# Rebuilding a cross attention: all-heads values product, fewer and wider operations, and the residual sum moved to GpSimd

## The diff under test

`x = x + moved` is made by GpSimd, in place. The scores of eight heads lie in two banks, made by two products of 64 contracted rows each against two heads' keys; from the second tile on the mask is one row instead of a full product. VectorE subtracts each head's maximum for eight heads at once and ScalarE takes one exponential of 616 columns. The probabilities stay undivided: they are turned in overlapping blocks of 103, multiplied by block-wise values with a column of ones beside each head (so that the sum comes out of the product), divided after it and turned. The values are laid out by twelve transfers. The normalisations and half of the weights' rounding go to ScalarE; the weights' sums are made at the end of the stage before, their rounding starts earlier. `AHEAD` goes from 10 to 9, the bank of the queries serves the output projection too, and the output weights come in another order of rows.

```diff
+            sp.wait_ge(values_zero, 1)
+            sp.wait_ge(v_kept, 1)
+            source = v_ones.rearrange("k (q c r n) d -> k q c r n d", q=2, c=2, r=2)
+            for m, j, k, first, count in SEGMENTS:
+                c, n = divmod(j, 2)
+                for q in range(2):
+                    sp.dma_start(x0.values[first:first + count, 2 * q:2 * q + 2, m, j * (DK + 1):(j + 1) * (DK + 1)],
+                                 source[k:k + count, q, c, :, n]).then_inc(x0.values_in, 16)
+            sp.wait_ge(x0.values_in, 2 * len(SEGMENTS) * 16)
...
+            nc.gpsimd.memset(x0.values[:], 0.0).then_inc(values_zero, 1)
+            nc.gpsimd.memset(v_ones, 1.0).then_inc(ones_made, 1)
...
-                        nc.scalar.activation(x0.keys[r, :, g * K:(g + 1) * K],
+                        nc.scalar.activation(x0.keys[r, :, g % 2 * K:(g % 2 + 1) * K],
...
+                    nc.scalar.copy(v_ones[:, :, 0:DK], psG[0:K].rearrange("k (h n) -> k h n", h=H)).then_inc(v_kept, 1)
...
+            def weight_sums(t, p):
+                for u in range(2 * (t - SUMS_AT), 2 * (t - SUMS_AT) + 2) if t >= SUMS_AT else ():
+                    act.wait_ge(ffn_in[u // 4], 64)
+                    if u:
+                        act.wait_ge(x0.summed, u)
+                    nc.scalar.activation(ffn.ternary(1), ffn.raw(u), ACT.Abs,
+                                         accum_out=x0.sums[:, u // 4, u % 4:u % 4 + 1]).then_inc(x0.summed, 1)
+            run_stages(act, [(1, high_x), (0, high_weights), (2, square_sums), (2, context), (2, weight_sums)])
...
+GROUPS = 4
+BLOCKS = 3
+ROWS = 103
+STARTS = (0, ROWS, HC * K - ROWS)
+SEGMENTS = tuple((m, j, k, first, count) for m, j, k, first, count in (
+    (0, 0, 0, 0, K), (0, 1, 0, K, ROWS - K), (1, 1, ROWS - K, 0, 2 * K - ROWS), (1, 2, 0, 2 * K - ROWS, 2 * ROWS - 2 * K),
+    (2, 2, 2 * ROWS - 2 * K, 2 * ROWS - STARTS[2], 3 * K - 2 * ROWS), (2, 3, 0, ROWS - K, K)))
 class Context:
     def __init__(self, ph):
-        self.keys = ph.sb("keys", [P, DC, HC * K])
-        self.values = ph.sb("values", [K, H, DK])
+        self.keys = ph.sb("keys", [P, DC, 2 * K])
+        self.values = ph.sb("values", [ROWS, GROUPS, BLOCKS, HC * (DK + 1)])
+        self.values_in = ph.sem("values_in")
+        self.sums = ph.sb("sums", [P, 2, 4])
+        self.summed = ph.sem("summed")
         self.bias = ph.sb("bias", [P, 2, K], BF16)
         self.wh = ph.sb("wh", [P, 2, DC, D], BF16)
...
+        psT, psQ, psY = ps[:, 0], ps[:, 1], ps[:, 1]
...
+        psS = ps[:, 2:4, 0:HC * K]
+        psP = lambda g: ps[0:ROWS, 4 + g % 2, 0:BLOCKS * P]
+        psO = ps[:, 6:8, 0:2 * HC * (DK + 1)]
+        psO_heads = psO.rearrange("t q (n k) -> t q n k", k=DK + 1)
...
             def move(t, p):
-                freed(pool, x_moved, t)
-                nc.gpsimd.tensor_tensor(moved[:, p], q_hat[:, t], gf[:], ALU.mult).then_inc(moved_ready, 1)
+                nc.gpsimd.tensor_tensor(q_hat[:, t], q_hat[:, t], gf[:], ALU.mult).then_inc(moved_ready, 1)
+                reached(pool, moved_ready, t)
+                nc.gpsimd.tensor_tensor(x[:, t], x[:, t], q_hat[:, t], ALU.add).then_inc(x_moved, 1)
...
+                steps = [(rs[:, p, 0:1], mv[:, p, 1:2], eps[:], ALU.add),
+                         (rs[:, p, 1:2], rs[:, p, 0:1], minus_half[:, 0:1], ALU.pow),
+                         (rs[:, p, 2:3], mv[:, p, 0:1], rs[:, p, 1:2], ALU.mult),
+                         (rs[:, p, 3:4], rs[:, p, 2:3], minus_one[:], ALU.mult)]
+                for n, (to, u, v, op) in enumerate(steps):
+                    if n:
+                        reached(pool, rs_ready, t, n, 4)
+                    nc.gpsimd.tensor_tensor(to, u, v, op).then_inc(rs_ready, 1)
+            def integers_of_weights(u):
+                pool.wait_ge(clipped, u + 1)
+                nc.gpsimd.tensor_scalar(ffn.ternary(u), ffn.raw(u), -1.0, 1.0, ALU.max, ALU.mult).then_inc(w_ready, 1)
             def roots(t, p):
...
-                reached(dve, moved_ready, t)
-                nc.vector.tensor_tensor(x[:, t], x[:, t], moved[:, p], ALU.add).then_inc(x_moved, 1)
                 reached(dve, x_moved, t)
...
-            def normalise(t, p):
-                reached(dve, rstd_ready, t)
-                freed(dve, xnT_psum, t)
-                nc.vector.tensor_scalar(xn[:, p, :], x[:, t], mv[:, p, 0:1], rstd[:, p:p + 1],
-                                        ALU.subtract, ALU.mult).then_inc(xn_ready, 1)
...
-            def tops(chunks):
-                def stage(t, p):
-                    for j in chunks:
-                        reached(dve, scores, t, j + 1, DC)
-                        freed(dve, exp_ready, t, j + 1, DC)
-                        nc.vector.tensor_reduce(ntop[:, p, j * HC:(j + 1) * HC], psS(j), AX_X, ALU.max,
-                                                negate=True).then_inc(top_ready, 1)
-                return stage
-            def divide(half):
-                def stage(t, p):
-                    heads = slice(half * H // 2, (half + 1) * H // 2)
-                    reached(dve, exp_ready, t, 2 * half + 2, DC)
-                    nc.vector.reciprocal(inv[:, p, heads], total[:, p, heads]).then_inc(inv_ready, 1)
-                    reached(dve, inv_ready, t, half + 1, 2)
-                    nc.vector.tensor_tensor(probs[:, p, heads], probs[:, p, heads],
-                                            inv[:, p, heads].unsqueeze(2).to_broadcast([P, H // 2, K]),
-                                            ALU.mult).then_inc(probs_ready, 1)
-                return stage
+            def shift(q, t, p):
+                reached(dve, scores, t, q + 1, 2)
+                eight = slice(8 * q, 8 * q + 8)
+                masked = psS.rearrange("t r (n k) -> t r n k", n=HC)
+                nc.vector.tensor_reduce(top[:, p, eight].rearrange("t (r n) -> t r n", r=2), masked, AX_X,
+                                        ALU.max).then_inc(top_ready, 1)
+                reached(dve, top_ready, t, q + 1, 2)
+                freed(dve, pT_psum, t, GROUPS, GROUPS)
+                nc.vector.tensor_tensor(probs[:, p, 2 * q:2 * q + 2].rearrange("t r (n k) -> t r n k", n=HC), masked,
+                                        top[:, p, eight].rearrange("t (r n) -> t r n", r=2).unsqueeze(3)
+                                        .to_broadcast([P, 2, HC, K]), ALU.subtract).then_inc(shifted, 1)
+            def combine(t, p):
+                reached(dve, mixed, t, GROUPS, GROUPS)
+                nc.vector.reciprocal(inv[:, p].rearrange("t (q n) -> t q n", q=2), psO_heads[:, :, :, DK]).then_inc(inv_ready, 1)
+                reached(dve, inv_ready, t)
+                freed(dve, aT_psum, t, back=1)
+                nc.vector.tensor_tensor(a[:].rearrange("t (q n k) -> t q n k", q=2, k=DK), psO_heads[:, :, :, 0:DK],
+                                        inv[:, p].rearrange("t (q n) -> t q n", q=2).unsqueeze(3)
+                                        .to_broadcast([P, 2, H // 2, DK]), ALU.mult).then_inc(a_ready, 1)
             def low_a(t, p):
...
+            def clip_weights(u):
+                dve.wait_ge(scaled, u + 1)
+                nc.vector.tensor_scalar(ffn.raw(u), ffn.raw(u), -ROUND, 1.0, ALU.add, ALU.min).then_inc(clipped, 1)
...
+            run_stages(dve, [(4, combine), (3, of(1, shift)), (4, low_a), (0, statistics), (0, once(weight_sum)),
+                             (2, of(0, shift)), (4, residual), (1, low_xn), (1, once(weight_means)), (2, chunk(clip_weights)),
+                             (AHEAD, early(new_statistics)), (AHEAD, early(new_mean_and_variance)),
+                             (AHEAD + 2, early(peak)), (AHEAD + 2, early(factor))])
...
+            def normalise(t, p):
+                reached(act, rs_ready, t, 4, 4)
+                freed(act, xnT_psum, t)
+                nc.scalar.activation(xn[:, p, :], x[:, t], ACT.Identity, scale=rs[:, p, 1:2],
+                                     bias=rs[:, p, 3:4]).then_inc(xn_ready, 1)
...
-            def exponentials(chunks):
-                def stage(t, p):
-                    for j in chunks:
-                        reached(act, top_ready, t, j + 1, DC)
-                        freed(act, pT_psum, t, DC, DC)
-                        freed(act, inv_ready, t, 2, 2)
-                        for n in range(HC):
-                            h = j * HC + n
-                            e = nc.scalar.activation(probs[:, p, h], psS(j)[:, n], ACT.Exp, bias=ntop[:, p, h:h + 1],
-                                                     accum_out=total[:, p, h:h + 1])
-                        e.then_inc(exp_ready, 1)
-                return stage
+            def exponentials(q, t, p):
+                reached(act, shifted, t, q + 1, 2)
+                nc.scalar.activation(probs[:, p, 2 * q:2 * q + 2], probs[:, p, 2 * q:2 * q + 2], ACT.Exp).then_inc(exp_ready, 1)
...
+            def scale_weights(u):
+                if u == 0:
```

(206 more changed lines are left out.)

88 lines of the change are left out of this document (23 added, 65 removed).

## What the kernel has to compute

```python
x = x + _L0_attn_ref(_layernorm(x), W_q, W_k, W_v)      # Q_hat * global_feat, added to x
x = x + _L0_xattn_ref(_layernorm(x), ctx, ctx, mask, Wq, Wk, Wv, Wo)
x = x + _L0_ffn_ref(_layernorm(x), w1, b1, w2, b2)      # activations and weights quantised
...
def _L0_xattn_ref(query, key, value, mask, Wq, Wk, Wv, Wo):
    Q, K, V = proj(query, Wq, Nq), proj(key, Wk, Nk), proj(value, Wv, Nk)
    scores = jnp.einsum('bhqd,bhkd->bhqk', Q, K) / np.sqrt(D_KEY)
    scores = jnp.where(mask[:, None, None, :] == 0, NEG_INF, scores)
    scores = jnp.where(causal[None, None, :, :], NEG_INF, scores)
    out = jnp.einsum('bhqk,bhkd->bhqd', jax.nn.softmax(scores, axis=-1), V)
    return out.transpose(0, 2, 1, 3).reshape(B, Nq, D_MODEL) @ Wo
...
scale = 1.0 / jnp.clip(jnp.mean(jnp.abs(w)), 1e-05)     # weight_quant of the FFN
q = jnp.clip(jnp.round(w * scale), -1.0, 1.0) / scale
```

## The kernel as it stood

| | before |
|---|---|
| median of 3 runs | 1111.63 us (1111.58 to 1112.87) |
| the profiled execution | 1109.29 us, span 1107.5 us |
| PE busy in the span | 976.1 us (88%) |
| DVE busy | 760.2 us (69%) |
| ACT busy | 649.0 us (59%) |
| POOL busy | 364.7 us (33%) |
| granted clock, slowest core | 0.955 of full speed |

### Profiler output for the unedited kernel

One profiled execution on the slowest core, in us unless ns is written; L12 is line 12 of the kernel. 1 busy time (PEld: TensorE's weight loads), 2 busy tenths in 40 slices (PEclk: granted clock), 3 DMA queues, 4 the chain that ended last, 5 costly groups with the idle time before them and its releaser, 6 DMA issues. The chain is left out here.

```text
span 1107.5 us, 25000 instructions; the slowest of 8 cores (1100.5 to 1107.5 us)
## 1 busy us (share of the span) xinstructions
PE 976.1 (88%) x9707; PEld 656.5 (59%) x9707; DVE 760.2 (69%) x1565; ACT 649.0 (59%) x1422; POOL 364.7 (33%) x635
## 2 busy tenths in 40 slices
PE   3999985899988957988868999999999985999996
PEld 1454434666655623444437868777778764577885
DVE  4435425679999736798936888888888883556553
ACT  3334327877656727997956666766656632327663
POOL 2433432113334306688741022232232132342000
PEclk9999997999999978998998999999999996899999
DMA  8500900000000032000001000010000000614550
GB/s 263 161 2 4 301 0 1 1 2 2 1 2 2 2 112 89 1 1 1 1 17 68 2 2 3 2 40 3 2 2 3 2 2 5 212 39 145 187 167 36
DMA packets 13454, 52.24 MB, mean 47 GB/s; under 512 B 2635, under 2 KB 2891, under 8 KB 10008
## 3 DMA queue, kind: packets, MB, share of 16 engines
q1 hardware_dynamic: 12904, 47.49, 13.2%
q10 hardware_dynamic: 432, 3.15, 1.0%
HBM read 49.58 MB, written 1.05 MB: 46 GB/s over the span
## 5 line engine op out<-in xcount | busy, mean ns | idle before, releaser
L643 ACT ACTIVATE x_probs<-x_banks,x_ntop 128x77 f32<-128x77 f32 x256 | 79.2, 336 | 21.3 <-DVE x_ntop L525 21.3
L1115 PE MATMUL f_banks<-store_store,f_qhT 128*128 128x512 bf16 x256 | 59.5, 387 | 2.3 <-DVE all_x L1026 1.5
L1105 PE MATMUL f_banks<-store_first,f_qxT 128*128 128x512 bf16 x128 | 41.4, 407 | 22.6 <-ACT f_qxT L1041 22.6
L2255 DVE TENSOR_TENSOR store_store<-store_store 128x1024 bf16<-128x1024 f32 x30 | 37.2, 1240 | 27.9 <-ACT store_store L2333 27.8
L643 ACT ACTIVATION_READ_ACCUMULATOR x_probs<-x_banks,x_ntop 128x1 f32 x256 | 55.3, 216 | 0.0
L990 DVE SCALAR_TENSOR_TENSOR f_hid<-f_banks,store_scale,f_b 128x512 f32<-128x512 f32 x64 | 45.4, 746 | 13.3 <-DMA f_b<-in_b_f 8.5
L1850 PE MATMUL a_banks<-a_xh,store_wh 128*128 128x128 bf16 x512 | 50.5, 222 | 3.2 <-ACT a_v L1684 1.8
L2585 PE MATMUL l_banks<-all_x,store_store 128*128 128x256 bf16 x384 | 48.4, 277 | 4.2 <-DVE all_x L2311 3.2
L1850 PE MATMUL a_banks<-a_xl,store_wh 128*128 128x128 bf16 x512 | 50.2, 221 | 0.0
L1850 PE MATMUL a_banks<-a_xh,store_wl 128*128 128x128 bf16 x512 | 50.2, 221 | 0.0
L346 PE MATMUL a_banks<-a_wh,a_xh 128*128 128x512 bf16 x192 | 50.2, 384 | 0.0
(11 more groups left out here) (416 smaller groups left out, 2927.3 us busy)
## 6 DMA issues: line engine op xcount, KB each, us to landing
store_store<-in_w_f SPq DMA_DIRECT2D x32, 512.0 KB, 4.2
store_store<-in_w_f SPq DMA_DIRECT2D x8, 1024.0 KB, 17.4
all_x<-in_x SPq DMA_DIRECT2D x16, 256.0 KB, 3.2
store_store<-in_w_x SPq DMA_DIRECT2D x4, 1024.0 KB, 9.0
store_store<-in_w_a ACTq DMA_DIRECT2D x3, 1024.0 KB, 12.2
store_store<-in_w_x0q SPq DMA_DIRECT2D x1, 1024.0 KB, 8.2
store_store<-in_w_x0k SPq DMA_DIRECT2D x1, 1024.0 KB, 11.2
store_store<-in_w_x0v SPq DMA_DIRECT2D x1, 1024.0 KB, 12.9
```

Source lines behind the costliest of these rows:

```text
L643: e = nc.scalar.activation(probs[:, p, h], psS(j)[:, n], ACT.Exp, bias=ntop[:, p, h:h + 1], accum_out=total[:, p, h:h + 1])
L1105: mm = nc.tensor.matmul(psH(n), qxT[:, p, c, :], ffn.up(c)[:, n * D:(n + 1) * D], start=c == 0, stop=c == DC - 1)
L1115: mm = nc.tensor.matmul(psY, qhT[:, p, c, :], ffn.down(c), start=c == 0, stop=c == FC - 1)
L2255: nc.vector.tensor_tensor(wl[:, r].rearrange("p w c t -> p (w c t)"), raw[:, r], wh[:, r].rearrange("p w c t -> p (w c t)"), ALU.subtract) ...
```

## Measured

Run time went up by 4.6%.

| | before | after |
|---|---|---|
| median | 1111.61 us (1109.6 to 1112.87) | 1162.71 us (1161.1 to 1162.97) |
| ratio | | 1.0458, 95% interval 1.044 to 1.0477 |
| span of the slowest core | 1107.5 us | 1159.2 us |
| DVE / ACT busy | 760.2 / 649.0 us | 712.7 / 619.2 us |
| POOL / PE busy | 364.7 / 976.1 us | 432.6 / 999.1 us |

The change costs 51 us: slower, where faster was forecast.

What follows compares the result with a forecast made beforehand. VectorE bounds the first cross attention before, TensorE after, at 12.7 us a tile. Tiles with weights gain 5 to 6 us, the start 5 to 6: 1111.6 - 11.5 is about 1100 us, range 1085 to 1115.

Steps and rivals of the forecast that it cites:

- GpSimd ... some 5 us a tile with the roots, 7 with weights; it is early enough: First cross attention: GpSimd's second pass of 1.3 us makes some 5 us a tile, 7 with weights, early enough.
- 12.7 a tile with the waits left: First cross attention: TensorE then sets the pace, about 12.3 us of work a tile, 12.7 with waits.
- VectorE sets the pace ... eight tiles with weights gain 0.7 each: Middle of the stage: VectorE paces at 13.38 us a tile; eight tiles with weights gain 0.7 each, 5 to 6 us.
- The start gains 5 to 6: Start of the stage: weight sums moved into the stage before, where TensorE is the limit, gain 5 to 6 us.
- the gain forecast in all: Whole kernel: tiles with weights and the start together gain 11.5 us, from 1111.6 to about 1100.
- The other sizes: Stage's parts: subtraction 0.8 us, exponentials about 0.7, values product 54, turning 29; score halves and mask row save some 27.
- The strongest way to slower: Scores' row halves do not overlap, 1.3 us a tile; shared-bank handovers 0.7 more; 1120 us; slower in all 0.15.

## Review

### Why the prediction was wrong

**Main cause.** The change turned GpSimd's pass over each of eight weight chunks from addition and multiplication into maximum and multiplication, and that takes 7.08 us instead of 1.90. The long pass held up the next tile's first work and closed a ring of 17.42 us a tile. With this pass alone put back the changed kernel fell from 1162.71 to 1135.68 us, 27.0 of the 51 us. With also a new order on ScalarE, the copy of the queries and three other copies put ahead of the exponential that waits for VectorE, it took 1111.62 us, the time of before: the other 24 us. The shares depend on which comes first. The new order alone gave 10.2 us, since in the tiles with the slow pass the wait that it removes is covered, and the pass put back after it 40.9. The slow pass put into the kernel before, and nothing else of the change, made that one 1166.34 us, 4.8% more.

**Step by step.** "The two repairs" are the addition pass and the new order together. *"GpSimd ... some 5 us a tile with the roots, 7 with weights; it is early enough"*: this is the step that failed. It took 1.90 us for the new pass from the old one, across a change of operation, and it counted GpSimd's load but not its place. With the slow pass GpSimd had 10.7 us of work in a tile with weights, not 7, and even so it was busy only 11.5 of 20 us. Yet the pass stood in its order ahead of the next tile's movement and sum, VectorE waited 4.9 us a tile for that sum, and VectorE and ScalarE had to come round before the next chunk: a ring of 17.42 us a tile.

*"12.7 a tile with the waits left"*, TensorE's pace, failed by the waits. TensorE's work was sized well (12.3 us a tile forecast, 12.4 measured; with the two repairs a tile took 12.63 us, 98% of it busy), but with the addition pass alone a tile took 13.76 us. The exponential of one half, which had to wait for VectorE, stood on ScalarE ahead of the copy that TensorE wanted. TensorE waited 1.3 us a tile for it, at a granted clock of 1.00.

*"VectorE sets the pace ... eight tiles with weights gain 0.7 each"* was sized from one interval of 13.38 us. In the five tiles behind the first one the kernel before took 12.38 us each and TensorE was busy 97% of it, so nothing was to be had there: with the two repairs they took 63.15 us instead of 61.88. The last ten took 122.68 instead of 127.94 (before, then with the two repairs: PE, PEld, DVE, ACT, POOL busy, clock):

```profile
272.91:400.85 127.94, 115.14 (x1102) 75.06 (x1098) 109.51 (x230) 80.60 (x343) 42.34 (x74) 0.95 0.01 1
...
278.83:401.51 122.68, 115.15 (x1073) 90.99 (x1080) 76.09 (x171) 62.14 (x111) 41.62 (x101) 0.99 0.00 1
```

VectorE's work fell by 33 us there and TensorE's stayed at 115 us, so only its 12.8 us of idle time could be gained, and 5.3 were. How much of that is VectorE's relief and how much the weight chunks, which are done earlier now, was not separated. That 5.3 is near the size forecast, 5 to 6, is luck: the forecast took it from VectorE's pace in the tiles with weights, and TensorE's idle time gave it.

*"The start gains 5 to 6"* came out on the other side. From the first movement to the first residual it took 46.09 us with the two repairs and 43.35 before. The first query product now waits for the mean of the weights and starts 12.37 us after the first movement instead of 8.05. So of the gain forecast in all, 11.5 us, nothing was left even with the two repairs.

*The other sizes* held. VectorE's subtraction took 0.80 us, an exponential 0.71; the values product 55.8 us in all (54 forecast), the turning 30.0 (29). The two row halves of the scores did overlap: they push the same number of columns through TensorE as the full product did, in 26.7 us instead of 43.9, and with the mask row 26 us were saved (27 forecast). The strongest way to slower that the prediction named was that they would not; the real one was not on its list.

**What the sum on GpSimd is worth.** With the slow pass kept, VectorE making the sum took 1156.69 us, 6 us less; with the two repairs there was no difference (0.999 and 0.9993 of the time of before). It made the ring longer by 0.62 us a tile.

**The length of the pass.** The Trainium skill, GPSIMD Engine Reference, section 4.1 Engine selection, lists add, mul and max together and calls one-input operations roughly line-rate. The addition pass is in keeping with that, at 0.93 ns an element of a partition; the pass of maximum and multiplication, at 3.46 ns, is not, and the measurement decides.

### What to carry to other kernels

Cost an engine's new operation by a row with the same operations, not by the old one of the same shape. Then look at what stands behind it in that engine's order: an engine 40% idle still sets the pace when its long pass lies between two others' work. And before a rebuild that relieves a busy engine, measure how busy the next one is over several tiles: here TensorE was at 97% in the first five tiles and 90% in the last ten, and relieving VectorE and ScalarE could bring little.

### What the runs showed of the hardware

A GpSimd TENSOR_SCALAR of maximum and multiplication over 128x2048 took 7.08 us, of addition and multiplication 1.90 us, both f32 to bf16, in four kernels each. Whether the maximum alone or the pair is slow was not tried, nor were the operations tried on the same input: the addition takes numbers near the rounding constant of 1.5 * 2^23, the maximum small ones.

A VectorE TENSOR_SCALAR from f32 to f32 of 128x512, 0.54 us alone, took 7.11 us when it started 0.26 us after such a GpSimd pass, and ended 0.28 us after it. Under the shorter passes of the kernel before its median was already 1.77 us. By the Trainium skill, SBUF — State Buffer, section SBUF: two separate sides, VectorE in a two-port mode and GpSimd take their shared ports for a whole instruction and the other one waits; the trace agrees with the waiting, and in which mode VectorE ran no run here shows. The kernel before with only that pass slow took 1.0479 of its time, and this group of VectorE grew by 41 us. The changed kernel has this normalising on ScalarE, at 0.80 us a tile, and did not pay in this way: VectorE's subtraction (0.80 us) and clipping (1.23 us) took as long with the pass of 7.08 us as with that of 1.90.
